# First attention: the output product from fp16 high and low parts

## Chip, cores and metric

The kernel runs on one core of a Trainium2 chip. The metric is device time in microseconds (us), the median of several runs of one launch. Engines are named as in the profile: PE is TensorE, DVE is VectorE, ACT is ScalarE, POOL is GpSimd, SP is SyncE, which here issues DMAs.

## The reference

Two blocks run one after the other on 2048 tokens of width 128. Each has an attention and a mixture of experts whose outputs are multiplied and added to the input. What matters here is the first attention, with 16 heads of width 64:

```
xn = layernorm(x)
Q, K, V = xn @ Wq.T + bq, xn @ Wk.T + bk, xn @ Wv.T + bv       # 16 heads of 64
scores = einsum('bnhd,bmhd->bhnm', Q, K) * (SCALE * adaptive_scale) / TEMP
w = softmax(scores, axis=-1)
attn = einsum('bhnm,bmhd->bnhd', w, V).reshape(B, N, H * HD)
y = xn + (attn @ Wo.T + bo)
```

All inputs and the output are fp32. Only the last product, `attn @ Wo.T`, is touched by the change.

## The kernel before

Everything of the first attention stands in `first_block`. Its loop runs over 16 heads h and, in each, over 64 steps k: 4 blocks nb of 512 queries times 16 tiles mt of 128 keys (`STEPS`). A step is called a unit.

For each unit PE makes the scores of 128 keys by 512 queries (two matmuls, lines 876 and 877), ACT takes their exponential from PSUM into one of seven buffers (line 1179), POOL subtracts its bf16 part to get a low part (line 1275), and PE multiplies both parts with the values (twelve small matmuls, lines 816 to 819). The values of a unit come four steps after its scores (`LAG`). The exponential uses a maximum per query that was found a head earlier, from products of a tile of 128 queries with all keys (`maximum`: four matmuls, lines 922 and 923, into four banks, then one DVE reduce over 2048 columns, line 1318). A head has 16 such maxima; they stand at the steps 8, 11, 15, 18, 24, 27, 31, 34, 40 and so on (`MAX_AT`). Four projections per head, two heads ahead, stand at the steps 5, 21, 37 and 53 (`PROJ_AT`): three fp16 matmuls of 128x512 each, lines 895 to 897, with weights high, high, low.

When the 16 key tiles of a query block are done, DVE divides the sums into the contexts (`contexts`, lines 1284 and 1288). Two heads lie side by side in 128 columns. For each pair of heads i and each block n there are two jobs on PE: T turns the contexts with four fp32 transposes (line 835), and ACT copies the result from PSUM to `ctxT` in fp32 (line 1087); W multiplies `ctxT` with the pair's 128x128 output weights `wo` in one fp32 product (line 841), and DVE adds the result to `yT` (line 1295). `jobs_of` puts T and W at the steps 25 and 29, 41 and 45, 57 and 61 of odd heads and at 9 and 13 of the following even head, so there are 32 of each; the last T and W follow the loop. Head 0 has none.

Scores and jobs share two PSUM banks in turn (`S_BANKS`, `SHARED_USES`). `shared_bank_free` makes each use wait until the use two places before it has been taken out of its bank: a unit's by ACT's exponential, a job's by whoever counts up `job_done`. With a T between unit k and unit k+1, the scores of unit k+2 so wait for that T's `job_done`.

Each engine's order is written out by hand in its own loop. On PE a step is: scores, job, projection, maximum, values of four steps before. On ACT: exponential, then the job. On DVE the order of a step k is:

```
if k > 1 and projection_at(h, k - 2):
    low(*projection_at(h, k - 2))
if k > 0 and (h, k - 1) in JOB_AT:
    job(JOB_AT[h, k - 1])
for g, m in maxima_at(h, k):
    maximum(g, m)
if (h, k) in GATE_AT:
    gate(*GATE_AT[h, k])
```

and then the weights of a later head (at step 62) and the contexts (at steps 6, 22, 38, 54). `gate` holds pieces of the second layer norm of the first mixture of experts, at the steps 12 and 44 of most heads. DVE so does the part of a job that stands at step k after the maximum of step k and before that of k+2. The weights of the next heads are split into fp16 high and low by `weights` (lines 1300 and 1304). `load_wo` on SP's queue loads the output weights of a pair behind the W that last used the former ones.

Of the kernel before, what the change touches and what calls it, by code (L numbers as in the profile page):

```python
# [17 lines left out]
F16 = mybir.dt.float16  # L18
I32 = mybir.dt.int32
ALU = mybir.AluOpType  # L20
ACT = mybir.ActivationFunctionType
AX_X = mybir.AxisListType.X

P = 128
N = 2048
D = 128
NT = N // P
BLK = 512
NB = N // BLK
# [57 lines left out]
def ge(eng, sem, value):  # L87

    if isinstance(value, Count):
        value = value.value() if isinstance(value.i, int) else base(eng, sem, value) + value.plus  # L90
    if not (isinstance(value, int) and value <= 0):
        eng.wait_ge(sem, value)
# [136 lines left out]
def blk(t, b):  # L229
    return t[:, b * BLK:(b + 1) * BLK]  # L230
# [185 lines left out]
STEPS = NB * NT  # L416
UNITS = H * STEPS
LAG = 4
PBUF = 7
SETS = 3  # L420
OW = HD + 1
# [99 lines left out]
def first_block(nc, K):  # L521

    ps, ident, yT, xnT, xn_high, xn_low = K.ps, K.ident, K.yT, K.xnT, K.xn_high, K.xn_low
    bank = lambda b: ps[:, b, :]
    with ExitStack() as ctx:
        sb = lambda n, w, dt=F32, p=P: ctx.enter_context(nc.sbuf_tensor(n, [p, w], dt))
        sem = lambda n: ctx.enter_context(nc.semaphore(n))
# [11 lines left out]
        q_stack, k_stack, q_row, k_low, q_upper = (part(i) for i in range(5))  # L539
        prob_space = sb("prob_space", 3 * PBUF * BLK, F16)  # L540
        prob, prob_low = prob_space[:, 0:2 * PBUF * BLK].bitcast(F32), prob_space[:, 2 * PBUF * BLK:3 * PBUF * BLK]
        prob_high = prob.bitcast(BF16).rearrange("p (n two) -> p n two", two=2)[:, :, 1]
        w_kq, w_high, w_low = some("w_kq", P), some("w_high", P, F16), some("w_low", P, F16)
        head_cols, kq_cols = some("head_cols", 2), some("kq_cols", 2)
        wo = sb("a0_wo", D)
        with ExitStack() as before:
            in_kq32 = expert_part(7)
        kq32_both = sb("kq32", 2 * BLK)
        top, halves = sb("top", 2 * NT, F16), sb("top_halves", 2 * EARLY, F16)
        o_rz = some("o_rz", TPB)  # L550
        ctxt, ctxT = sb("contexts", NT * P), sb("contextsT", BLK)
        all_ones = sb("all_ones", P, F16, 2)
        kq32 = lambda f, n: ctxT[:, :] if f == 1 else blk(kq32_both, n % 2)
        O = ps[:, O_BANK:O_BANK + 2, 0:TPB * OW].rearrange("p b (j w) -> p b j w", w=OW)

# [5 lines left out]

        sorter_space = Space(prob_space[:, 2 * V_RING * BLK:2 * PBUF * BLK])
        empty = all_values[:, 0:2 * TILES * RW].bitcast(F32)
# [57 lines left out]
        wo_loaded = sem("wo_loaded")  # L621
# [5 lines left out]
        job_ready, job_done = sem("job_ready"), sem("job_done")  # L627
        max_mm, max_taken = sem("max_mm"), sem("max_taken")
        scored, exp_done, low_done, pv_done = (sem(n) for n in ("scored", "exp_done", "low_done", "pv_done"))
        ctx_ready = sem("ctx_ready")  # L630
        block = ctx.enter_context(nc.Block())

        unit_bank = lambda u: bank(S_BANKS[USE_OF["unit", u] % len(S_BANKS)])
        job_bank = lambda j: bank(S_BANKS[USE_OF["job", j] % len(S_BANKS)])
# [17 lines left out]
        def shared_bank_free(eng, use):  # L652

            if USE_OF[use] >= len(S_BANKS):
                kind, n = SHARED_USES[USE_OF[use] - len(S_BANKS)]
                eng.wait_ge(exp_done if kind == "unit" else job_done, n + 1)
# [142 lines left out]
        def _(pe):  # L799
            def pv(u):  # L800
                h, k = divmod(u, STEPS)
                nb, mt = divmod(k, NT)
                pe.wait_ge(low_done, u + 1)
                if mt == 0:

                    ge(pe, ctx_ready, (h * NB + nb - 1) * 2)
                if u == 0:
                    pe.wait_ge(v_low, V_EARLY)
                    pe.wait_ge(v_late, VALUE_UNITS - V_EARLY)
                    pe.wait_ge(ones_set, 2)  # L810
                at = u % PBUF * BLK
                buf = lambda t, j: t[:, at + j * P:at + (j + 1) * P]
                v = values[:, mt, h, :]
                for j in range(TPB):
                    o = O[:, nb % 2, j, :]
                    pe.matmul(o, buf(prob_high, j), v[:, 0:OW], start=(mt == 0 and j == 0), stop=False,  # L816
                              skip_group_check=True)
                    pe.matmul(o[:, 0:HD], buf(prob_high, j), v[:, OW:VW], start=False, stop=False, skip_group_check=True)  # L818
                    mm = pe.matmul(o, buf(prob_low, j), v[:, 0:OW], start=False, stop=(mt == NT - 1),  # L819
                                   skip_group_check=True)  # L820
                mm.then_inc(pv_done, 1)

            def job(what):
                kind, i, n = what
                j = JOB[what]
                out = job_bank(j)
                shared_bank_free(pe, ("job", j))
                if kind == "N":
                    pe.wait_ge(max_taken, taken(i * NT + (n + 1) * NT // 2))
                    at = (i % 2) * NT + n * NT // 2  # L830
                    pe.transpose(out.bitcast(F16)[0:NT // 2, 0:P], top[:, at:at + NT // 2], K.ident16[:, :]).then_inc(job_ready, 1)
                elif kind == "T":
                    pe.wait_ge(ctx_ready, ((2 * i + 1) * NB + n + 1) * 2)
                    for t in range(TPB):
                        mm = pe.transpose(out[:, t * P:(t + 1) * P],
                                          ctxt[:, (n * TPB + t) * P:(n * TPB + t + 1) * P], ident[:, :])
                    mm.then_inc(job_ready, 1)
                else:
                    pe.wait_ge(job_done, JOB["T", i, n] + 1)
                    pe.wait_ge(wo_loaded, i * 16 + 16)  # L840
                    pe.matmul(out, wo[:, :], ctxT[:, :], start=True, stop=True).then_inc(job_ready, 1)

            def units_of_values(a, b):
                for u in range(a, b):
# [68 lines left out]
            def maximum(g, nt):  # L913

                s = g % SETS
                if nt == 0:
                    pe.wait_ge(k_doubled, (g + 1) * NB * 16)
                pe.wait_ge(max_taken, taken(g * NT + nt))
                pe.wait_ge(proj_done, min(H * NB, (g + 1) * NB + nt // 4 + 1))
                q = slice(nt * P, (nt + 1) * P)  # L920
                for mb in range(0, NB, 2):
                    pe.matmul(bank(M_BANK + mb), q_row[s][0:HD, q], blk(k_stack[s], mb)[0:HD, :], start=True, stop=True)  # L922
                    mm = pe.matmul(bank(M_BANK + mb + 1), q_upper[s][HD:P, q], blk(k_stack[s], mb + 1)[HD:P, :], start=True,  # L923
                                   stop=True)
                mm.then_inc(max_mm, 1)
# [12 lines left out]
            for t in range(NT):  # L938
                pe.wait_ge(xnT_ready, t // TPB + 1)
                pe.matmul(ps[:, 4 + t // TPB, (t % TPB) * P:(t % TPB + 1) * P], xnT[:, t * P:(t + 1) * P], wvo,  # L940
                          start=True, stop=True).then_inc(multiplied, 1)
# [37 lines left out]
            for b in range(NB):  # L979
                pe.wait_ge(moved, CT_MOVED + b + 1)  # L980
                ge(pe, added, BASE_ADDED + b - 1 if b > 1 else 0)
                for t in range(b * TPB, (b + 1) * TPB):
                    pe.matmul(ps[:, b % 2, (t % TPB) * P:(t % TPB + 1) * P], cT[:, t * P:(t + 1) * P], b2,
                              start=True, stop=True).then_inc(multiplied, 1)
# [8 lines left out]
            for i in range(2 * EARLY):  # L993
                half_of_maximum(i)
                if V_EARLY + 2 + i < VALUE_UNITS:
                    units_of_values(V_EARLY + 2 + i, V_EARLY + 3 + i)
            pe.wait_ge(added, BASE_ADDED + NB)
            job(("N", 0, 0))

            def turn(p):  # L1000
# [57 lines left out]
            for h in range(H):  # L1058
                for k in range(STEPS):
                    scores(h * STEPS + k)  # L1060
                    if (h, k) in JOB_AT:
                        job(JOB_AT[h, k])
                    if projection_at(h, k):
                        projection(*projection_at(h, k))
                    for g, m in maxima_at(h, k):
                        maximum(g, m)
                    if h * STEPS + k >= LAG:
                        pv(h * STEPS + k - LAG)
            for u in range(UNITS - LAG, UNITS):
                pv(u)  # L1070
# [4 lines left out]
        def _(act):  # L1075
            def job(what):
                kind, i, n = what
                j = JOB[what]
                if kind == "W":
                    return  # L1080
                act.wait_ge(job_ready, j + 1)
                if kind == "N":
                    ge(act, row_sent[n], i * 16)
                    act.activation(row[:, n * P:(n + 1) * P], job_bank(j).bitcast(F16)[0:NT // 2, 0:P], ACT.Copy,
                                   scale=-1.0).then_inc(job_done, 1)
                else:
                    act.activation(ctxT[:, :], job_bank(j), ACT.Copy).then_inc(job_done, 1)

            def whole(f, n):
                act.wait_ge(proj_ready, f * NB + n + 1)  # L1090
# [83 lines left out]
            for h in range(H):  # L1174
                for k in range(STEPS):
                    u = h * STEPS + k
                    act.wait_ge(scored, u + 1)
                    ge(act, pv_done, u + 1 - PBUF)
                    act.activation(blk(prob, u % PBUF), unit_bank(u), ACT.Exp).then_inc(exp_done, 1)  # L1179
                    if (h, k) == ROOT_AT:  # L1180
# [98 lines left out]
        def _(dve):  # L1279
# [10 lines left out]
            def job(what):  # L1290
                kind, i, n = what
                j = JOB[what]
                if kind == "W":
                    dve.wait_ge(job_ready, j + 1)
                    dve.tensor_tensor(blk(yT, n), blk(yT, n), job_bank(j), ALU.add).then_inc(job_done, 1)  # L1295

            def weights(g):
                s = g % 2
# [796 lines left out]
```

## Time and profile before

| | us |
|---|---|
| median of three runs | 1626.11 |
| lowest and highest | 1621.93, 1630.44 |
| profiled execution | 1625.41 |
| its span, first to last instruction | 1623.7 |
| PE busy | 1455.6 |
| POOL busy | 1307.1 |
| DVE busy | 1061.2 |
| ACT busy | 913.9 |

The span is that of the profiled execution; the 1.7 us around it are no instruction's. The attention loop runs from 249 us, where POOL's first subtraction starts, to 1376 us. An engine's busy time is the union of its instructions. Matmuls overlap in the profile and their ends are modelled, so the starts of successive instructions say more of PE's pace than their durations. In a timeline a figure in brackets is the idle time of the engine just before, with what ended it.

### The profile page before, as it was taken

Reading aid. Unit: us, or ns where it says so; the run is one execution under the profiler, and the core shown is the slowest. Engines: PE = TensorE matmul, PEld = TensorE weight load, DVE = VectorE, ACT = ScalarE, POOL = GpSimd, SP = SyncE. Lnnn points to the kernel's source line nnn. Section 1 sums busy time; section 2 is a strip of 40 time slices with the busy share of each in tenths; the row PEclk is TensorE's granted clock in tenths of the full one; section 3 lists DMA queues with packets and bytes.
Section 4 is the critical chain, followed back from the end, with each engine's and each line's share of the span. In section 5 each row is a group of like instructions: output and inputs, shape, how many; then the busy total and the mean of one; then the engine's idle time right before and its main releaser. Section 6 shows DMA issues by size and latency. Waiting matters only on the chain. (4 is left out here: it accounts for less than half of the span.)

```text
span 1623.7 us, 45931 instructions
## 1 busy us (share of the span) xinstructions
PE 1455.6 (90%) x18473; PEld 852.6 (53%) x18473; DVE 1061.2 (65%) x1274; ACT 913.9 (56%) x1563; POOL 1307.1 (81%) x1285
## 2 busy tenths in 40 slices
PE   4796998999999999998999999999999999299792
PEld 2232774555555555555555555555555555154582
DVE  8868446766676676667667767766666620786454
ACT  3531544656566666665666666666666665266551
POOL 6763447999899999899899999999999998267064
PEclk9656999999999999999999999999999999599996
DMA  4323111100100100010011001001000000232212
GB/s 159 98 66 86 48 48 53 46 18 20 28 20 18 30 20 19 21 27 20 18 25 25 19 20 28 20 20 28 18 18 19 4 2 2 97 94 74 68 44 100
DMA packets 61905, 64.36 MB, mean 40 GB/s; under 512 B 11889, under 2 KB 54265, under 8 KB 61442
## 3 DMA queue, kind: packets, MB, share of 16 engines
q1 hardware_dynamic: 57090, 51.92, 12.1%
q0 software_dynamic: 4608, 9.51, 1.7%
q8 instruction: 151, 2.47, 0.6%
q14 instruction: 56, 0.46, 0.1%
HBM read 22.37 MB, written 15.88 MB: 24 GB/s over the span
## 5 line engine op out<-in xcount | busy, mean ns | idle before, releaser
L1275 POOL TENSOR_TENSOR prob_space<-prob_space 128x512 f16<-128x512 f32 x1024 | 1058.0, 1062 | 68.7 <-ACT prob_space L1179 51.6
L1179 ACT ACTIVATE prob_space<-ps 128x512 f32<-128x512 f32 x1024 | 605.0, 598 | 421.6 <-PE ps L877 420.3
L1318 DVE TENSOR_REDUCE top<-ps 128x1 f16<-128x2048 f32 x242 | 554.5, 2291 | 188.3 <-PE ps L923 188.0
L816 PEld LDWEIGHTS ps<-values,prob_space 128*128 128x128 bf16 x4096 | 384.7, 98 | 215.5 <-issue 70.1
L816 PE MATMUL ps<-values,prob_space 128*128 128x65 f16 x4096 | 487.3, 194 | 2.3 <-POOL prob_space L1275 1.6
L818 PE MATMUL ps<-values,prob_space 128*128 128x64 f16 x4096 | 484.6, 195 | 0.0
L819 PE MATMUL ps<-values,prob_space 128*128 128x65 f16 x4096 | 481.9, 193 | 0.0
L818 PEld LDWEIGHTS ps<-values,prob_space 128*128 128x128 bf16 x4096 | 386.1, 98 | 91.8 <-issue 12.1
L876 PE MATMUL ps<-set 128*128 128x512 f16 x1024 | 389.7, 381 | 4.6 <-DVE yT L1295 3.0
L877 PE MATMUL ps<-set 65*128 65x512 f16 x1024 | 392.1, 383 | 0.0
L819 PEld LDWEIGHTS ps<-values,prob_space 128*128 128x128 f16 x4096 | 385.3, 99 | 0.0
L922 PE MATMUL ps<-set 64*128 64x512 f16 x484 | 146.6, 383 | 27.7 <-DVE top L1318 27.7
L1313 DVE TENSOR_TENSOR set<-kq,set 128x512 f16<-128x512 f32 x56 | 73.8, 1317 | 137.6 <-ACT set L1097 137.6
L923 PE MATMUL ps<-set 64*128 64x512 f16 x484 | 146.7, 383 | 0.0
L876 PEld LDWEIGHTS ps<-set 128*128 128x128 f16 x1024 | 99.2, 97 | 6.8 <-DVE yT L1295 3.4
L877 PEld LDWEIGHTS ps<-set 65*128 65x128 f16 x1024 | 99.6, 97 | 0.2
L1270 POOL DMA_INDIRECT chosen<-yT,a_wo x40 | 38.3, 957 | 71.1 <-DVE yT L1402 64.8
L922 PEld LDWEIGHTS ps<-set 64*128 64x128 f16 x484 | 26.8, 94 | 121.8 <-DVE top L1318 69.6
L2005 POOL DMA_INDIRECT chosen<-f_y_sorted,f_rows x40 | 38.8, 970 | 61.0 <-DVE f_y_sorted L1980 54.3
L1394 DVE SCALAR_TENSOR_TENSOR contexts<-ps,contexts 128x512 f16<-128x512 f32 x40 | 27.6, 691 | 45.7 <-ACT contexts L1163 45.7
L1093 ACT ACTIVATE kq<-ps,kq_cols 128x512 f32<-128x512 f32 x60 | 46.6, 777 | 15.3 <-PE ps L897 9.4
L1097 ACT ACTIVATE set<-ps,kq_cols 128x512 f16<-128x512 f32 x64 | 49.4, 772 | 0.0
(390 smaller groups left out, 2012.4 us busy)
## 6 DMA issues: line engine op xcount, KB each, us to landing
set<-set SPq DMA_DIRECT2D x320, 64.0 KB, 2.0
contexts<-in_f_w SPq DMA_DIRECT2D x8, 512.0 KB, 3.9
yT<-in_f_w SPq DMA_DIRECT2D x12, 288.0 KB, 2.8
sorted<-values SPq DMA_DIRECT2D x1, 2600.0 KB, 9.8
sorted<-d_empty SPq DMA_DIRECT2D x1, 2600.0 KB, 9.1
prob_space<-sorted SPq DMA_DIRECT2D x1, 2080.0 KB, 11.8
f_rows<-sorted SPq DMA_DIRECT2D x1, 2080.0 KB, 12.2
yT<-chosen SPq DMA_DIRECT2D x8, 256.0 KB, 3.3
```

The source lines that it names most:

```text
L816: pe.matmul(o, buf(prob_high, j), v[:, 0:OW], start=(mt == 0 and j == 0), stop=False, skip_group_check=True)
L818: pe.matmul(o[:, 0:HD], buf(prob_high, j), v[:, OW:VW], start=False, stop=False, skip_group_check=True)
L819: mm = pe.matmul(o, buf(prob_low, j), v[:, 0:OW], start=False, stop=(mt == NT - 1), skip_group_check=True)
L876: pe.matmul(unit_bank(u), k_stack[s][:, m], blk(q_stack[s], nb), start=True, stop=False)
L877: pe.matmul(unit_bank(u), k_low[s][0:HD + 1, m], blk(q_row[s], nb)[0:HD + 1, :], start=False, stop=True).then_inc(scored, 1)
L922: pe.matmul(bank(M_BANK + mb), q_row[s][0:HD, q], blk(k_stack[s], mb)[0:HD, :], start=True, stop=True)
L923: mm = pe.matmul(bank(M_BANK + mb + 1), q_upper[s][HD:P, q], blk(k_stack[s], mb + 1)[HD:P, :], start=True, stop=True)
L1097: act.activation(blk(k_stack[f % SETS], n), proj_bank(f, n), ACT.Identity, bias=kq_cols[f % 2][:, 1:2], scale=kq_cols[f % 2][:, 0:1]).then ...
L1179: act.activation(blk(prob, u % PBUF), unit_bank(u), ACT.Exp).then_inc(exp_done, 1)
L1275: pool.tensor_tensor(blk(prob_low, u % PBUF), blk(prob, u % PBUF), blk(prob_high, u % PBUF), ALU.subtract).then_inc(low_done, 1)
L1313: dve.tensor_tensor(blk(q_stack[s], n), kq32(f, n), blk(k_stack[s], n), ALU.subtract).then_inc(split, 1)
L1318: dve.reduce_max(top[:, at:at + 1], ps[:, M_BANK:M_BANK + NB, :].rearrange("p b w -> p (b w)"), AX_X).then_inc(max_taken, 1)
```

## The change

The fp32 product W becomes three fp16 products: high weights by high contexts, high weights by low contexts, low weights by high contexts, summed in the same PSUM bank. For this

- ACT's copy of a turned block goes to the first half of `ctxT` as fp16 (`ctxT_high`) and counts up a new semaphore `turned_high` instead of `job_done`;
- DVE subtracts that copy from the block in PSUM, as fp16, into the second half (`ctxT_low`), and this counts up `job_done`;
- DVE splits a pair's output weights, times 64, into `wo_high` and `wo_low`, in front of the subtraction for the pair's first block (n = 0);
- DVE's add to `yT` becomes a multiply by 1/64 and an add in one instruction;
- the row of ones that an earlier stage multiplies with is now a slice of `wo_low`.

```diff
+WO_SCALE = 64.0
@@ first_block
-        wo = sb("a0_wo", D)
+        wo, wo_high, wo_low = sb("a0_wo", D), sb("wo_high", D, F16), sb("wo_low", D, F16)
...
-        all_ones = sb("all_ones", P, F16, 2)
+        all_ones = wo_low[0:2, :]
+        ctxT_high, ctxT_low = (ctxT[:, :].bitcast(F16)[:, i * BLK:(i + 1) * BLK] for i in range(2))
...
-        ctx_ready = sem("ctx_ready")
+        ctx_ready, turned_high, wo_split = sem("ctx_ready"), sem("turned_high"), sem("wo_split")
@@ job on PE
                     pe.wait_ge(job_done, JOB["T", i, n] + 1)
-                    pe.wait_ge(wo_loaded, i * 16 + 16)
-                    pe.matmul(out, wo[:, :], ctxT[:, :], start=True, stop=True).then_inc(job_ready, 1)
+                    pe.wait_ge(wo_split, 2 * i + 2)
+                    pe.matmul(out, wo_high[:, :], ctxT_high, start=True, stop=False)
+                    pe.matmul(out, wo_high[:, :], ctxT_low, start=False, stop=False)
+                    pe.matmul(out, wo_low[:, :], ctxT_high, start=False, stop=True).then_inc(job_ready, 1)
@@ job on ACT
-                    act.activation(ctxT[:, :], job_bank(j), ACT.Copy).then_inc(job_done, 1)
+                    act.activation(ctxT_high, job_bank(j), ACT.Copy).then_inc(turned_high, 1)
@@ job on DVE
                 if kind == "W":
                     dve.wait_ge(job_ready, j + 1)
-                    dve.tensor_tensor(blk(yT, n), blk(yT, n), job_bank(j), ALU.add).then_inc(job_done, 1)
+                    dve.scalar_tensor_tensor(out=blk(yT, n), in0=job_bank(j), scalar=1.0 / WO_SCALE, in1=blk(yT, n), op0=ALU.mult,
+                                             op1=ALU.add).then_inc(job_done, 1)
+                elif kind == "T":
+                    if n == 0:
+                        dve.wait_ge(wo_loaded, i * 16 + 16)
+                        dve.tensor_scalar(wo_high[:, :], wo[:, :], WO_SCALE, None, ALU.mult).then_inc(wo_split, 1)
+                        dve.wait_ge(wo_split, 2 * i + 1)
+                        dve.scalar_tensor_tensor(out=wo_low[:, :], in0=wo[:, :], scalar=WO_SCALE, in1=wo_high[:, :], op0=ALU.mult,
+                                                 op1=ALU.subtract).then_inc(wo_split, 1)
+                    dve.wait_ge(turned_high, i * NB + n + 1)
+                    dve.tensor_tensor(ctxT_low, job_bank(j), ctxT_high, ALU.subtract).then_inc(job_done, 1)
```

## Rows read from the trace of the kernel before

**Rows 1.** The page, part 1: busy time, share of the span, instructions.
```profile
PE 1455.6 (90%) x18473; PEld 852.6 (53%) x18473; DVE 1061.2 (65%) x1274; ACT 913.9 (56%) x1563; POOL 1307.1 (81%) x1285
```

**Rows 2.** Waits of POOL, 325 to 1247 us: total us, times, longest.
```profile
POOL prob_space L1275 <- ACT prob_space L1179: 44.1, 100, 2.4
```

**Rows 3.** Waits of PE, 325 to 1247 us.
```profile
PE ps L876 <- DVE yT L1295: 3.0, 3, 1.0
```

**Rows 4.** Windows: length, busy PE, PEld, DVE, ACT, POOL; granted clock, DMA.
```profile
1269.00:1337.00 68.00, 67.62 (x1030) 38.91 (x1026) 29.66 (x20) 42.47 (x73) 68.00 (x70) 1.00 0.01 2
1376.00:1381.00 5.00, 3.21 (x18) 1.34 (x18) 0.79 (x3) 0.60 (x1) 0.00 (x0) 0.77 0.00 0
```

**Rows 5.** Timeline of ACT, 495 to 509 us: start, us.
```profile
496.87 0.60 ACT L1179 ACTIVATE prob_space<-ps 128x512 f32<-128x512 f32 x1 [0.85 <-PE ps L877]
497.67 0.60 ACT L1179 ACTIVATE prob_space<-ps 128x512 f32<-128x512 f32 x1 [0.21 <-PE ps L877]
499.48 0.60 ACT L1179 ACTIVATE prob_space<-ps 128x512 f32<-128x512 f32 x1 [1.21 <-PE ps L877]
500.29 0.60 ACT L1179 ACTIVATE prob_space<-ps 128x512 f32<-128x512 f32 x1 [0.21 <-PE ps L877]
...
506.40 0.60 ACT L1179 ACTIVATE prob_space<-ps 128x512 f32<-128x512 f32 x1 [0.21 <-PE ps L877]
...
507.90 0.60 ACT L1179 ACTIVATE prob_space<-ps 128x512 f32<-128x512 f32 x1
```

**Rows 6.** Timeline of PE around a projection, 506.2 to 506.8 us.
```profile
506.24 0.39 PE L895 MATMUL ps<-xn_high,w_high 128*128 128x512 f16 x1
506.47 0.38 PE L896 MATMUL ps<-xn_low,w_high 128*128 128x512 f16 x1
```

**Rows 7.** Timelines of DVE and PE at the W of head 2.
```profile
410.69 0.86 DVE L122 BATCH_NORM_STATS2 f_w<-g 128x6 f32<-128x128 f32 x4
411.47 0.67 DVE L1295 TENSOR_TENSOR yT<-yT,ps 128x512 f32<-128x512 f32 x1
...
412.19 0.39 PE L876 MATMUL ps<-set 128*128 128x512 f16 x1
```

**Rows 8.** Timelines of POOL, DVE, PE and ACT at a T of head 3.
```profile
492.09 5.32 POOL L1275 TENSOR_TENSOR prob_space<-prob_space 128x512 f16<-128x512 f32 x5
...
492.45 2.28 DVE L1318 TENSOR_REDUCE top<-ps 128x1 f16<-128x2048 f32 x1
...
493.12 0.60 PE L835 MATMUL ps<-ident,contexts 128*128 128x128 f32 x4
...
493.81 0.59 ACT L1087 ACTIVATE contextsT<-ps 128x512 f32<-128x512 f32 x1
...
494.79 0.38 PE L876 MATMUL ps<-set 128*128 128x512 f16 x1
```

**Rows 9.** Timelines of DVE and PE at a W of head 6 whose add comes late.
```profile
695.68 0.69 DVE L1295 TENSOR_TENSOR yT<-yT,ps 128x512 f32<-128x512 f32 x1
...
696.42 0.39 PE L876 MATMUL ps<-set 128*128 128x512 f16 x1 [0.98 <-DVE yT L1295]
```

**Rows 10.** Views of four DVE lines: count, shortest, median and longest ns.
```profile
L1394 DVE SCALAR_TENSOR_TENSOR contexts<-ps,contexts x40: 690/691/693, 157.4 to 243.3; 128x512 f16<-128x512 f32 x40
...
L1295 DVE TENSOR_TENSOR yT<-yT,ps x31: 669/686/689, 357.3 to 1370.9; 128x512 f32<-128x512 f32 x31
...
L1300 DVE CAST w_high<-w_kq x13: 374/799/1057, 320.8 to 1172.7; 128x128 f16<-128x128 f32 x13
...
L1304 DVE TENSOR_TENSOR w_low<-w_kq,w_high x13: 291/1027/1030, 321.9 to 1173.6; 128x128 f16<-128x128 f32 x13
```

**Rows 11.** Timelines of DVE and PE at the third T of head 5.
```profile
670.18 2.28 DVE L1318 TENSOR_REDUCE top<-ps 128x1 f16<-128x2048 f32 x1
...
671.89 0.38 PE L876 MATMUL ps<-set 128*128 128x512 f16 x1
```

**Rows 12.** Timeline of PE behind the loop.
```profile
1378.73 2.05 PE L841 MATMUL ps<-contextsT,a_wo 128*128 128x512 f32 x2 [0.73 <-issue]
```

## Prediction

> **What bounds the kernel now.** The page's busy shares come first: PE 90% of the span, POOL 81% [rows 1]. Neither share says which of the two sets the pace of the attention loop (heads 0 to 15, 249 to 1376 us), so I read the waits of both. From head 1 to head 13 (325 to 1247 us) POOL waits 100 times, 44.1 us in all, for an exponential of ACT [rows 2]. In the same stretch PE's own list has no wait for POOL at all; it has waits for DVE, such as that of the scores for the add of W [rows 3]. So in heads 1 to 13 (and in head 14 up to about k = 16) the chain is PE: scores, values, and what is put between them. In the rest of heads 14 and 15 POOL runs without a pause (68.00 of 68.00 us busy) [rows 4], and PE time costs nothing there.
>
> PE's pace is seen in the starts of the exponentials, since each follows its scores. A plain step takes 0.81 us (499.48 to 500.29), a step with one projection in it 1.50 (506.40 to 507.90), a step with one output product W in it 1.81 (497.67 to 499.48) [rows 5]. W so costs 1.00 us of PE, and a projection 0.69. All 28 W's of heads 1 to 14 have that same 1.81.
>
> **The change part by part.**
>
> *Output product, W.* One fp32 product goes, three fp16 products of 128x512 come, with the weights high, high, low: the very form of a projection, whose matmuls start 0.23 us apart [rows 6]. So W should cost 0.69 where it cost 1.00: 0.31 us saved each. Ends: 0.31, or nothing where DVE, not PE, gives back W's bank. The units and the jobs alternate over two banks, so the scores two places behind a job wait for that job's result to be taken. Where a piece of the second layer norm is put on DVE just ahead, the add comes late already: at 410.69 the statistics, at 411.47 the add, 0.67 long, and the scores at 412.19 directly behind it [rows 7]. Nine of the 28 adds are so (six like this one, three that hold PE for 1.0 us each, 3.0 in all [rows 3]). There a shorter W only makes PE wait longer. Saving: 19 x 0.31 = 5.9 us.
>
> The Trainium skill (FP8 and Floating Point Precision, TensorE Precision Notes) has a true fp32 product as four passes; by that rule the saving would be one pass of four, an estimate of 0.23 from the spacing of the projection's matmuls, and the sum would be 1.5 us later.
>
> *Turned contexts, T: the bank is given back later.* Before, ACT's copy alone freed T's bank. Now ACT's copy (fp16, same shape; 0.59 [rows 8], taken as unchanged) is followed by a DVE subtraction that reads the same bank, and that one frees it. It stands in DVE's order one step behind T's, which is behind the maximum of k = 24 (or 8, 40, 56). The trace shows what that means: that reduce runs from 492.45 for 2.28 us, to 494.73; T is on PE at 493.12, ACT copies from 493.81 to 494.40, and the scores that need the bank start at 494.79, just as DVE gets free [rows 8]. The subtraction itself I cost at 0.69: a 128x512 operation with one input in PSUM, one fp16 in SBUF and fp16 out takes 0.691 in the first mixture of experts, and the add of W, also half from PSUM, 0.67 to 0.69 in the loop [rows 10]. So it ends at about 494.76 + 0.69 = 495.45, and the scores can start 0.05 behind (in the trace an add that ends at 696.37 is followed by the scores at 696.42 [rows 9]): 495.50 instead of 494.79, a PE stall of 0.70. The order is so fixed that 25 of the 28 T's of heads 1 to 14 give 0.68 to 0.71 by the same sum; in three the reduce starts later against T (as at 670.18, with the scores at 671.89, which gives 1.3 [rows 11]), together 1.4 us more. Sum: 28 x 0.70 + 1.4 = 21.0 us. That such a late DVE release does stop PE is shown by the same add: PE stood 0.98 us before its scores [rows 9]. Queued behind the subtraction on DVE is the next maximum; its matmuls stand behind the stalled scores on PE, so it moves with PE and adds nothing.
>
> *Splitting the output weights.* Two DVE operations per pair of heads, ahead of the first T's subtraction: 128x128 fp32 to fp16, then a subtraction to fp16. They also stand behind the reduce, so their whole time is added to that T's stall. The nearest rows are the same two steps for the head weights: 0.374 to 1.057 and 0.291 to 1.030 us [rows 10]. At T POOL runs without a gap (five operations in 5.32 us from 492.09 [rows 8]), which I take to be what draws these rows out; so I go by their medians, 0.80 and 1.03, and 0.05 for the wait between: 1.9 us, ends 0.7 and 2.1. Seven pairs of heads count (heads 1 to 13; in head 15 no maximum stands ahead and POOL sets the pace): 13.3 us. The load of the weights is not moved, and no DMA is added.
>
> The Trainium skill (SBUF — State Buffer, "SBUF: two separate sides") has VectorE and GpSimd share a pair of ports as an exclusive lock, which an operation with two SBUF inputs takes and one with a PSUM input does not. By that rule the second split always waits while POOL runs, 2.1 us a pair, and the sum would be 1.4 us later; the rows agree with it (0.67 to 0.69 for every add from PSUM).
>
> *The rest.* The add of W becomes a multiply and add of the same shape (0.69 either way). DVE gets 32 x 0.69 and 16 splits, some 37 us in the span; it is 65% busy, and only its order matters. In head 15 a T or W later by a microsecond lies inside POOL's pace. Behind the loop the last T and W stand alone: the fp32 W takes 2.05 us at a clock granted at 0.77 in that stretch [rows 4, 12]; three fp16 matmuls at half the full clock would take about 1.4, and the subtraction adds 0.69 and a hand-over: 0.3 us more in all. The early use of the ones row, now a slice of the low weights, has no other work: nothing.
>
> **The sum.** 21.0 + 13.3 - 5.9 + 0.3 = 28.7 us on the profiled execution's 1625.41 us (span 1623.7): 1654. That execution is within 1 us of the median of the three runs, 1626.11, so the forecast stands at 1654.
>
> **Rivals.**
>
> *Hidden by POOL: no change, 1626.* If POOL really set the pace, both the stalls and the saving would fall into its queue. For it: POOL is 81% busy, and PE's reserve ahead of it could take up a short stall. Against it: the 44.1 us that POOL waits in just these heads, and no wait of PE for POOL. It would decide from a reserve of over 0.7 us behind T, and there is none: POOL's five operations end at 497.41 [rows 8], and the exponential that it needs next at 496.87 + 0.60 = 497.47 [rows 5]. Chance 0.09.
>
> *The release is not late: faster.* If the subtraction got onto DVE before the maximum, or the scores behind T did not need that bank, only the saving is left: at most 28 x 0.31 = 8.7 us, 1617. It decides from the point where DVE is free at ACT's end (494.40) and not at 494.73, and even then 0.69 + 0.05 leaves 0.35 of stall. The order of the code and of all 28 reduces speaks against it. Chance 0.04.
>
> *The subtraction is held by POOL too.* If it behaved like the second split (1.03 with POOL running, and up to one POOL operation of waiting) the 28 stalls would grow by about 0.7 each: 20 us more, 1674. Against it: the add of W, with one input in PSUM, never reads more than 0.69. Chance 0.06.
>
> *The three products save nothing* (W's 1.00 being waits, not passes): 5.9 us more, 1660. It is inside the forecast's range.
>
> **How the numbers follow.** Forecast 0.81, hidden 0.09, faster 0.04, held 0.06. The forecast's own bounds: low, stalls of 0.60 each (16.8), splits at 0.7 (4.9), the saving everywhere (8.7): 13 us, 1638; high, stalls of 0.75 and the 1.4 (22.4), splits at 2.1 (14.7), no saving: 37 us, 1662. The range reaches a little to the cases on both sides: 1633 to 1668. About 0.5%, 8 us, is what a measurement of this kernel can tell from no change. Faster 0.04, same 0.09, slower 0.87.
>
> **What would show it.** In the profile of the changed kernel: a W step of about 1.50 in the exponentials' starts where it was 1.81; a new wait of PE's scores for DVE's write of the turned contexts' low part, some 28 times, 0.7 each and 2.6 where the weights are split; DVE rows of 0.69 for that subtraction and 0.8 to 1.1 for the two splits; POOL's idle time ahead of its subtraction up by some 28 us. Heads 14 (behind k = 16) and 15 should keep their length. The forecast is wrong if the subtraction runs before the reduce, if the scores behind T start as before, or if POOL's idle time stays while PE waits for POOL.

## The result, and the profile after

The changed kernel takes 1670.29 us, the median of four runs (1661.37 to 1670.88), against 1625.66 before: a ratio of 1.026, with a 95% interval of 1.0216 to 1.0304. That is 44.6 us slower, where 28.7 were forecast; the sign and most of the places were foreseen, the size was not, and the time lies 2 us above the range.

The page's first part, with the columns of [rows 1]:

```profile
PE 1463.2 (88%) x18505; PEld 860.5 (52%) x18505; DVE 1106.9 (66%) x1322; ACT 913.9 (55%) x1563; POOL 1309.3 (78%) x1285
```

DVE has 46 us more, PE 8 more although its products became shorter. The next view answers to [rows 2] and [rows 3]: waits of POOL and then of PE in heads 1 to 13 (325 to 1290 us now), total, times, longest.

```profile
POOL prob_space L1279 <- ACT prob_space L1183: 74.3, 148, 2.4
...
PE ps L880 <- DVE contextsT L1309: 25.6, 27, 2.7
PE ps L926 <- DVE top L1332: 21.1, 21, 2.3
PE ps L880 <- DVE yT L1299: 7.0, 9, 2.1
```

Line 880 is now the first matmul of the scores, 1309 DVE's subtraction for T, 1299 the add of W. The wait for line 1309 is new; that for the add has grown from 3.0 to 7.0. POOL waits 30 us longer for exponentials, as it must when PE is late. A T of head 3 with no split, in the timelines of DVE, PE and ACT, answers to [rows 8]:

```profile
519.86 2.29 DVE L1332 TENSOR_REDUCE top<-ps 128x1 f16<-128x2048 f32 x1 [0.35 <-PE ps L927]
522.06 0.68 DVE L1309 TENSOR_TENSOR contextsT<-ps,contextsT 128x512 f16<-128x512 f32 x1
...
522.80 0.39 PE L880 MATMUL ps<-set 128*128 128x512 f16 x1 [0.41 <-DVE contextsT L1309]
...
522.06 0.60 ACT L1183 ACTIVATE prob_space<-ps 128x512 f32<-128x512 f32 x1 [0.21 <-PE ps L881]
523.45 0.60 ACT L1183 ACTIVATE prob_space<-ps 128x512 f32<-128x512 f32 x1 [0.80 <-PE ps L881]
524.90 0.60 ACT L1183 ACTIVATE prob_space<-ps 128x512 f32<-128x512 f32 x1 [0.85 <-PE ps L881]
525.70 0.60 ACT L1183 ACTIVATE prob_space<-ps 128x512 f32<-128x512 f32 x1 [0.21 <-PE ps L881]
527.21 0.60 ACT L1183 ACTIVATE prob_space<-ps 128x512 f32<-128x512 f32 x1 [0.91 <-PE ps L881]
```

The subtraction starts when the reduce is through, the scores 0.06 us behind its end. The step between the exponentials there is 1.39 where it was 0.81: a stall of 0.58. The step with W is 1.51 where it was 1.81 [rows 5]. The idle time in brackets is less than the stall, since matmul ends are modelled; the exponentials' starts are the better measure.

The first T of the same pair, with the split ahead of it, in the timelines of DVE, POOL, PE and ACT, and then the granted clock around it (the windows' columns are those of [rows 4]):

```profile
498.07 2.28 DVE L1332 TENSOR_REDUCE top<-ps 128x1 f16<-128x2048 f32 x1
500.27 0.85 DVE L1304 TENSOR_SCALAR wo_high<-a_wo 128x128 f16<-128x128 f32 x1
501.16 1.03 DVE L1306 SCALAR_TENSOR_TENSOR wo_low<-a_wo,wo_high 128x128 f16<-128x128 f32 x1
502.11 0.68 DVE L1309 TENSOR_TENSOR contextsT<-ps,contextsT 128x512 f16<-128x512 f32 x1
...
497.71 4.32 POOL L1279 TENSOR_TENSOR prob_space<-prob_space 128x512 f16<-128x512 f32 x4
...
502.84 0.39 PE L880 MATMUL ps<-set 128*128 128x512 f16 x1 [2.27 <-DVE contextsT L1309]
...
500.24 0.60 ACT L1183 ACTIVATE prob_space<-ps 128x512 f32<-128x512 f32 x1 [0.21 <-PE ps L881]
503.49 0.60 ACT L1183 ACTIVATE prob_space<-ps 128x512 f32<-128x512 f32 x1 [2.65 <-PE ps L881]
505.28 0.60 ACT L1183 ACTIVATE prob_space<-ps 128x512 f32<-128x512 f32 x1 [1.20 <-PE ps L881]
506.79 0.60 ACT L1183 ACTIVATE prob_space<-ps 128x512 f32<-128x512 f32 x1 [0.91 <-PE ps L881]
508.83 0.60 ACT L1183 ACTIVATE prob_space<-ps 128x512 f32<-128x512 f32 x1 [1.45 <-PE ps L881]
```

```profile
498.00:504.00 6.00, 3.73 (x53) 2.32 (x54) 4.75 (x5) 2.32 (x5) 4.04 (x4) 1.00 0.26 57
504.00:508.00 4.00, 4.00 (x37) 2.14 (x38) 2.29 (x1) 1.28 (x3) 2.61 (x3) 0.57 0.00 0
508.00:514.00 6.00, 6.00 (x94) 3.34 (x91) 3.75 (x3) 2.98 (x5) 4.78 (x6) 1.00 0.01 3
```

The step is 3.25 us (500.24 to 503.49). And then comes what the prediction did not have: behind this pause of PE the granted clock fell from 2.4 to 1.2 GHz (0.57 in the mean of these 4 us). The three steps behind it take 1.79, 1.51 and 2.04 us, together 1.6 more than the same three steps of the T shown before (1.45, 0.80 and, with W, 1.51). Windows of whole heads show how often: in the kernel before the granted clock is 0.98 in heads 1, 2 and 12 and 1.00 in the others up to head 14; in this one it is 0.98 in heads 1, 3, 4, 8, 9, 10 and 11, and 0.96, two falls, in head 7. Heads 3, 5 and 7 of it:

```profile
473.30:548.10 74.80, 70.29 (x986) 40.42 (x985) 51.05 (x49) 44.43 (x77) 66.18 (x66) 0.98 0.09 21
...
619.50:694.90 75.40, 68.76 (x985) 39.84 (x984) 51.30 (x46) 47.06 (x80) 66.17 (x64) 1.00 0.09 20
...
766.20:846.40 80.20, 71.95 (x986) 41.33 (x984) 56.03 (x49) 44.50 (x77) 66.34 (x65) 0.96 0.09 19
```

Of the nine falls in heads 1 to 14, four come right behind a split (heads 3, 7, 9 and 11). Two more, in heads 7 and 8, come behind an add of W that has become later: the step there is 3.10 us where it was 1.99, since W is 0.30 shorter and the four pieces of the layer norm ahead of the add take 2.80 instead of 2.00. In these two places the kernel before has no fall. Head 7, after and before:

```profile
824.00:830.00 6.00, 5.87 (x57) 3.06 (x58) 2.41 (x3) 2.37 (x4) 2.97 (x3) 0.72 0.01 3
```

```profile
803.00:809.00 6.00, 5.72 (x80) 3.09 (x81) 4.00 (x3) 2.97 (x5) 4.64 (x5) 1.00 0.01 3
```

The other three come behind pauses that both kernels have: one at the start of head 1, and two at step 43 of even heads (4 and 10 here, 2 and 12 before). So the six falls more stand where the change made PE wait longer.

The second surprise is head 15. Timelines of DVE, POOL and PE there:

```profile
1369.34 9.86 DVE L1304 TENSOR_SCALAR wo_high<-a_wo 128x128 f16<-128x128 f32 x1
1379.24 0.29 DVE L1306 SCALAR_TENSOR_TENSOR wo_low<-a_wo,wo_high 128x128 f16<-128x128 f32 x1
...
1363.12 16.01 POOL L1279 TENSOR_TENSOR prob_space<-prob_space 128x512 f16<-128x512 f32 x16
...
1380.19 0.61 PE L880 MATMUL ps<-set 128*128 128x512 f16 x1 [4.36 <-DVE contextsT L1309]
```

The high part of the last split takes 9.86 us instead of 0.85. It ends 0.07 us behind POOL's sixteenth subtraction in a row, and POOL stops there only because PE stands (for 4.36 us) on the bank that waits for this very split.

The loop, from the first to the last of the 1024 exponentials, took 1126.1 us (246.4 to 1372.5) before and 1167.3 after (250.1 to 1417.4). Its 41 us are made up so, from the steps between exponentials (differences of about 1 us of either sign, which nearly cancel, are left out):

| | us |
|---|---|
| 21 stalls behind T without a split, heads 1 to 14 | +13.0 |
| 7 stalls behind T with a split | +17.9 |
| 28 shorter W's, 0.30 each | -8.4 |
| nine late adds of W, later against the shorter W | +4.3 |
| nine falls of the clock in heads 1 to 14 instead of three | +9.7 |
| head 15, with the stretch at the lower clock behind its stall | +4.8 |

Of the rest of the profile's 45.4 us, 3.7 lie ahead of the loop, where only the row of ones has another place: the loop's first exponential starts anywhere between 241.2 and 252.7 us in the profiles of this study, and between 246.4 and 252.7 in the three that have the old row. Some 0.5 lie behind the loop, where 0.3 were forecast.

### The profile page after: what moved, and what is told of

Read it like the earlier page. It is cut to its first block and busy times, and to the rows that moved or that the text cites. A ratio compares the mean times of both kernels' runs of the same rounds, so it can differ in the third digit from the quotient of the medians.

```text
span 1669.1 us, 46043 instructions
## 1 busy us (share of the span) xinstructions
PE 1463.2 (88%) x18505; PEld 860.5 (52%) x18505; DVE 1106.9 (66%) x1322; ACT 913.9 (55%) x1563; POOL 1309.3 (78%) x1285
## 5 line engine op out<-in xcount | busy, mean ns | idle before, releaser
L880 PE MATMUL ps<-set 128*128 128x512 f16 x1024 | 393.5, 384 | 39.4 <-DVE contextsT L1309 30.9
L926 PEld LDWEIGHTS ps<-set 64*128 64x128 f16 x484 | 26.9, 94 | 122.7 <-DVE top L1332 68.1
```

What stands on the lines that cost most here:

```text
L880: pe.matmul(unit_bank(u), k_stack[s][:, m], blk(q_stack[s], nb), start=True, stop=False)
```

## The experiments

**The split taken off DVE.** ACT makes the high part and scales the weights in place, POOL subtracts, both early in the odd head.

```diff
+SPLIT_AT = 20
@@ ACT, behind the exponential of step k
+    if h % 2 and k == SPLIT_AT:
+        ...
+        act.activation(wo_high[:, :], wo[:, :], ACT.Copy, scale=WO_SCALE).then_inc(wo_split, 1)
+        act.activation(wo[:, :], wo[:, :], ACT.Copy, scale=WO_SCALE).then_inc(wo_split, 1)
@@ POOL, behind the subtraction of step SPLIT_AT + 1
+    ...
+    pool.tensor_tensor(wo_low[:, :], wo[:, :], wo_high[:, :], ALU.subtract).then_inc(wo_split, 1)
@@ DVE, job T
-    if n == 0:
-        ...
```

> The changed kernel with the output weights split by ACT (high part and scaled copy) and POOL (low part) at steps 20 and 21 of the odd heads, so that DVE has only the subtraction behind T. Theory (a long PE stall costs its own length and then a stretch at the lower granted clock; a POOL without gaps holds the split in head 15): the step behind the first T of a pair falls from about 3.25 to 1.40 us (7 x 1.87 = 13 us), the four falls of the clock right behind these stalls go (some 7 us), head 15 gets back its 4.8 us; 1670 - 25 = 1645. Rival 1 (the falls of the clock are chance): the falls stay, 1652. Rival 2 (DVE's added work as such costs): 16 of 48 added operations go, and with them a third of the loss, 1655.

Measured 1649.39 us, ratio 1.0136 (1.011 to 1.0162). The step behind the first T fell to 1.39 to 1.75 us, no fall of the clock came behind any of these seven, and head 15 took 62.8 us from its first exponential to its last instead of 67.2 (62.5 before). The loop is 20 us shorter than in the changed kernel. That is less than the theory's 25 and nearer to the 18 of the first rival: the four falls behind the splits are gone, but heads 1 to 14 still have seven of the nine, because two came at pauses that have none in the changed kernel (one more at step 43 of even heads, and one in head 6). So this run alone doesn't tell the theory from that rival; the two runs with a pause of a set length, below, do. Four first T's kept 0.3 to 0.36 us more than the others.

**T and W one step later.**

```diff
-            jobs[16 * n + 25] = ("T", h // 2, n)
-            jobs[16 * n + 29] = ("W", h // 2, n)
+            jobs[16 * n + 26] = ("T", h // 2, n)
+            jobs[16 * n + 30] = ("W", h // 2, n)
```

and 10 and 14 for 9 and 13.

> The changed kernel with each T and W one step later, so that T's subtraction stands a step further behind the reduce. Theory (the place of the subtraction behind the reduce is what stalls PE): the stall of 0.59 behind the 21 other T's of heads 1 to 14 goes to nothing, that of the seven with a split falls from 2.4 to about 1.2, most falls of the clock go: 1670 - 12.4 - 8.4 - 7 = 1642; head 15 keeps its loss. Rival (DVE's added work as such costs, wherever it stands): within 5 us of 1670.

Measured 1637.65 us, ratio 1.0051 (1.0034 to 1.0067): 33 us of the 45 are gone, with every one of the added operations still there. PE's waits in heads 1 to 13:

```profile
PE ps L880 <- DVE yT L1299: 6.5, 9, 1.5
PE ps L880 <- DVE contextsT L1309: 6.2, 7, 1.2
```

The 27 waits for the subtraction have become 7, those with a split, and in heads 1 to 14 three falls of the clock are left, as many as before the change. So these 33 us were the price of where DVE's work stood, not of the work as such. Head 15 keeps its loss (68.1 us).

**Both edits together, and the control.**

> Both edits: splits by ACT and POOL, and T and W one step later. Theory: no stall behind T is left, and the shorter W gives 28 x 0.30 = 8.4 us; the late adds of W are relieved too (about 3 us): 1615 against 1626 before. Rival (the three products and the subtraction cost as such): not under 1626.

> The kernel before with T and W one step later and nothing else, as the control of the former two. Theory: T never held PE, so only the three late adds of W (1.0 us each) and a fall of the clock can go: 1619 to 1626. Rival (the place of the jobs is itself worth much): under 1615.

Both: 1628.39 us, ratio 0.9998 (0.9976 to 1.0021). The kernel before with the jobs a step later: 1629.93, ratio 1.0004 (0.9987 to 1.0021). So the step later is worth nothing by itself, and with the stalls gone the changed product is as fast as the old one, but not the 11 us faster that I expected. The stalls behind T are gone except one of 1.35 us in head 1, and each W saves its 0.30. It is given back at the adds of W: one at step 62 now stands behind the split of another head's weights (a step of 2.04 us behind it, where the control has 1.73), and two of the late adds hold PE 1.2 us longer than in the control. That rests on the steps of one profile each.

**The same with the third W back at its step.** One more edit: 29 instead of 30 for n = 2, so that the add comes ahead of the weights of step 62.

> As both, with W of the third block at step 61 as in the kernel before, so that DVE adds it ahead of the split of the next head's weights at step 62. Theory: the step behind it falls from 2.04 to 1.45 us or less in six heads, 3.6 us: 1624 to 1625, just under the kernel before. Rival (that wait is hidden elsewhere): the same as both, 1628.

> The same kernel as both_w61 once more, for a second profiled execution beside the first, whose loop held seven falls of the clock and took 1129.1 us although the kernel as a whole was faster than before. Theory (falls behind the pauses that both kernels share come and go from run to run; without them the loop is shorter than before by the 28 shorter W's, 8 us less the two late adds): with three falls in the loop it takes about 1120 us. Rival (the later T costs something that the profile hides): again 1126 or more with few falls.

Measured 1621.33 us, ratio 0.9969 (0.9952 to 0.9985), and in the repetition 1623.37, 0.9978 (0.9954 to 1.0002). PE's waits in heads 1 to 13, first run:

```profile
PE ps L834 <- ACT prob_space L1184: 6.1, 26, 0.2
PE ps L881 <- DVE yT L1311: 3.6, 3, 1.5
```

No wait for the subtraction stands in the list, and the add's are three again. The step behind that add fell from 2.04 to 1.45 us in all six heads, as expected. Odd heads without a fall of the clock take 70.2 us where they took 71.0 before (heads 3 and 13): the three W's. The two loops take 1129.1 and 1124.9 us, with seven and five falls from head 1 on; before, it was 1126.1 with three. Counted at 1.6 us each, two falls fewer would take the second loop to about 1122, nearer to the 1120 of the theory than to the rival's 1126; that is an estimate, and no profile with three falls was taken. So the version is 0.2 to 0.3% faster than the kernel before by the runs, at the edge of what they tell, and the profiles don't show that gain whole: the falls eat part of it, and the early start of the first one's loop (241.2 us) is not the change's.

**A pause of the same length without a split.** As in the first experiment, and DVE instead takes a maximum that nobody needs, from one SBUF tensor.

```diff
@@ DVE, job T
+    if n == 0:
+        dve.reduce_max(halves[:, 0:1], xnT[:, 0:1792], AX_X)
```

> As split_off_dve, and in the place of the split DVE takes a maximum over 1792 columns of one SBUF tensor, some 1.9 us, which nothing needs. So the first T of each pair is as late as in the changed kernel, but DVE does not read two SBUF tensors there. Theory (a PE stall of 2.4 us is what the clock falls behind; POOL without gaps holds operations on two SBUF tensors only): the step behind the first T is 3.2 us again, the clock falls behind some four of the seven, and head 15 keeps the 62.8 us of split_off_dve, since this maximum is not held: about 1665. Rival (the falls come of the splits themselves or by chance): no fall behind the seven steps, about 1658. Rival for head 15 (any DVE work in front of T is late there): head 15 takes 67 us again.

Measured 1666.27 us (two runs, 1661.79 and 1670.76), ratio 1.0244 (1.0204 to 1.0284). The step behind the first T is 3.3 to 4.0 us, and in six of the seven heads the clock falls behind it (four of seven in the changed kernel). Windows of heads 3 and 15 of this kernel, and of head 3 of the kernel of the first experiment:

```profile
471.70:547.40 75.70, 70.77 (x1003) 41.03 (x1000) 52.07 (x49) 45.15 (x80) 67.43 (x67) 0.98 0.09 20
...
1355.50:1419.00 63.50, 61.95 (x923) 35.32 (x920) 12.08 (x17) 40.20 (x70) 63.50 (x66) 1.00 0.01 2
```

```profile
465.20:537.50 72.30, 69.30 (x1004) 40.17 (x1001) 50.16 (x48) 45.13 (x80) 67.42 (x67) 1.00 0.10 21
```

So the fall belongs to the pause, not to the splits. And in head 15, where the split had stood for 9.86 us, this maximum is not held: it takes 2.01 us beside 14 subtractions of POOL in a row, the step there is 1.21 us and the head 62.8.

**A longer pause.** Two maxima of 2048 columns in the same place.

```diff
+        dve.reduce_max(halves[:, 0:1], xnT[:, 0:2048], AX_X)
+        dve.reduce_max(halves[:, 1:2], xnT[:, 0:2048], AX_X)
```

> As hold_short with two such maxima of 2048 columns, some 4.3 us. Theory: the step behind the first T grows by a further 2.4 us to 5.6, and the clock falls behind all seven: 7 x 2.4 + 3 x 1.7 = 22 us over hold_short. Rival (the falls are chance): 7 x 2.4 = 17 us and no more falls than there.

Measured 1699.7 us (two runs), ratio 1.0449 (1.0414 to 1.0485). All seven steps (6.2 to 6.6 us) have the fall behind them. Exponentials around that of head 3, and the windows of heads 3 and 5:

```profile
505.68 0.60 ACT L1184 ACTIVATE prob_space<-ps 128x512 f32<-128x512 f32 x1 [0.21 <-PE ps L882]
512.25 0.60 ACT L1184 ACTIVATE prob_space<-ps 128x512 f32<-128x512 f32 x1 [5.97 <-PE ps L882]
```

```profile
477.60:556.50 78.90, 71.51 (x999) 40.92 (x996) 54.39 (x50) 45.06 (x79) 67.30 (x67) 0.96 0.09 19
627.40:708.80 81.40, 71.87 (x1000) 41.19 (x997) 54.77 (x47) 47.77 (x82) 67.42 (x67) 0.96 0.08 19
```

0.96 where one fall gives 0.98: the clock is low for twice as long. It is 33 us over the shorter pause by the medians, 27 by the loops of the two profiles, where 22 were expected: the two maxima lengthen the step by some 2.9 instead of 2.4, and each fall lasts longer.

**How long POOL holds DVE.** One operation that nobody needs in the kernel before.

```diff
+PROBE_AT = ((15, 6),)
@@ DVE, end of a step
+    if (h, k) in PROBE_AT:
+        dve.tensor_scalar(w_high[0][:, :], w_kq[0][:, :], 64.0, None, ALU.mult)
```

> The kernel before, with one fp32 to fp16 multiply of 128x128 by a number, SBUF to SBUF, on DVE at step 6 of head 15, which nothing reads; DVE has nothing else until the contexts at step 22. Theory (while POOL goes from one subtraction to the next without a gap, DVE does not get in at all): the row takes 10 us or more, until something makes POOL pause. Rival (DVE waits for the end of the running POOL operation): at most 1.4 us, as in the heads before.

```profile
1312.30 23.18 DVE L1466 TENSOR_SCALAR w_high<-w_kq 128x128 f16<-128x128 f32 x1
1335.39 0.17 DVE L1285 RECIPROCAL o_rz<-ps 128x4 f32<-128x4 f32 x1
...
1310.40 24.99 POOL L1276 TENSOR_TENSOR prob_space<-prob_space 128x512 f16<-128x512 f32 x25
...
1336.17 1.09 PE L836 MATMUL ps<-ident,contexts 128*128 128x128 f32 x4 [4.73 <-DVE contexts L1289]
```

Timelines of DVE, POOL and PE: one 128x128 operation stands for 23.18 us, until POOL's run of 25 subtractions ends at 1335.39. It ends because the contexts behind the probe on DVE are late: the T at step 25 (line 836 here) waits 4.73 us for them, PE sends no scores in that time, and POOL gets no more work. Measured 1634.28 us, ratio 1.0049 (1.0027 to 1.007): an operation that elsewhere takes about 0.4 us (the shortest row of line 1300 [rows 10]) costs half a per cent. Head 15 takes 67.9 us in this profile, 62.5 before.

## Why the prediction was right, and where it was wrong

- *PE is the chain in heads 1 to 13.* Right: the stalls behind T come out one for one in the steps of the loop, and POOL's waits for exponentials rose by the same 30 us.
- *W saves 0.31.* Right: 1.81 to 1.51, in 24 of 28; the other four (1.45 to 2.04) stand in or right behind a stretch of the lower clock. The Trainium skill's four passes (FP8 and Floating Point Precision, TensorE Precision Notes) would have made it 0.23, an estimate; the trace gives 0.30, as the projection's step did.
- *Nine adds lose the saving.* The nine were right, but sized too small: 2.8 us lost were forecast, 4.3 measured. In two of them, those of heads 7 and 8 above, PE is held 1.1 us longer than before.
- *Each T stalls PE by 0.70.* The mechanism was right, the size 0.11 too large: on DVE an operation's start is recorded some 0.08 us before the recorded end of the one in front, as [rows 7] already had it (410.69 + 0.86, and 411.47), and the sum had put it 0.03 behind. 20 of the 21 T's without a split give 0.58 to 0.62.
- *The split costs 1.9 in seven heads.* Right there (0.85 and 1.03). T stalls and splits together were forecast at 34.3 us and measured 30.9.
- *"Heads 14 (behind k = 16) and 15 should keep their length."* Wrong for head 15. The step that failed is the bound "0.7 and 2.1" of the split and the view that a T later by a microsecond lies inside POOL's pace: the rows of the head weights were taken as the worst case, and all of them stand in heads where POOL waits for exponentials now and then. The runs showed an operation that stands until POOL has no more work, 9.86 us here and 23.18 in the probe. The trace of before had the sign of it: the subtraction of the projections, line 1313, usually 0.96 us, has rows of 3.24 and one of 6.52. What decides between the two was not found: the split of head 3 shown above took 0.85 us within the last two of four subtractions, which stand as close together as those of head 15 (starts 1.00 us apart in both, each 0.04 before the recorded end in front).
- *What the sum left out.* No term of the loop and no rival had the clock. I took a PE stall as costing its own length. Behind the longer ones the clock fell, six times more than before, 9.7 us. With head 15 this is 14.5 us, and with the smaller differences above the distance from 28.7 to the 41 of the loop.

The Trainium skill (SBUF — State Buffer, "SBUF: two separate sides") has the port pair that VectorE and GpSimd share as a lock held for a whole instruction, taken by two-port modes and by operations with two SBUF inputs. The runs agree with it on what is held: the multiply and the subtraction from SBUF were, the reduce from one SBUF tensor and the subtraction from PSUM (0.67 to 0.69 in all 32) were not. How long is another matter: the page's lock is for one instruction, and in head 15 "the other fully blocks" lasted to the end of a run of 16 and, in the probe, of 25.

## What to carry to other kernels

When a PSUM bank's release moves from one engine to another, read the new engine's order: it is late by whatever stands in front there. Moving the jobs one step gave back 33 us here, taking the split off DVE 21. Price a stall of the engine that sets the pace at more than its length if it is long: in this kernel those of 2.4 us and more often brought a stretch at the lower clock with them, for some 1.6 us more. And do not put a multiply or a subtraction between SBUF tensors, as in this split, on DVE's part of a path that matters while POOL runs without a pause; its usual duration, taken where POOL waits now and then, is no bound.

## What was unexpected of the hardware

In head 15 DVE's 128x128 multiply from SBUF did not get in between POOL's back-to-back instructions at all: 9.86, 10.86 (in the kernel with the jobs one step later) and 23.18 us, each time until POOL had nothing to do. In heads 1 to 13 the same multiply took 0.80 to 0.86 us in all seven rows of the changed kernel, and why it got in there is open. PE stalls of 0.6 us were followed by no fall of the clock in 20 of 20 cases, those of 2.4 to 2.9 in 4 of 7 and, in the kernel with the shorter maximum, those of 2.5 to 3.2 in 6 of 7, those of 5.4 and more, in the kernel with the longer one, in 7 of 7, with one profile of each kernel. Why one pause of some 2 us is followed by a fall and the same pause in another head is not was not settled: the pause at step 43 of the even heads was in heads 2 and 12 of the kernel before, and not in heads 4, 8 and 10.
